# The last sweep of a graph kernel: one block of each half at once, every fourth pair looked up by 0/1 matrices

**Trace summary.** How to read it: one execution, slowest core, us unless ns; L and a number is a source line. 1 busy time by engine, 2 the same in 40 slices (tenths; PEclk the granted TensorE clock), 3 DMA queues, 4 the chain that set the end, 5 groups by cost and what they waited for, 6 DMA issues and landing times. The chain is left out here.

```text
span 6743.0 us, 74852 instructions
## 1 busy us (share of the span) xinstructions
PE 3794.4 (56%) x18032; PEld 1937.9 (29%) x18032; DVE 3270.7 (49%) x4344; ACT 735.0 (11%) x1348; POOL 4517.7 (67%) x4719
## 2 busy tenths in 40 slices
PE   5676685778752222222222224676777364999996
PEld 2343342444431111111111112222222252333332
DVE  6878874777731111121111112344444686666664
ACT  0000001000010000001000001011111121222221
POOL 5556554777747777776777774677777235777776
PEclk9888886888865555555555555555555585555555
DMA  5454332444423333323333333444454293444443
GB/s 113 114 143 119 90 99 50 90 88 87 90 54 66 66 66 66 66 58 69 67 66 66 66 66 90 125 122 125 127 130 128 68 301 104 111 111 110 111 110 86
DMA packets 785013, 655.10 MB, mean 97 GB/s; under 512 B 330540, under 2 KB 698987, under 8 KB 780785
## 3 DMA queue, kind: packets, MB, share of 16 engines
q0 software_dynamic: 176192, 192.52, 17.6%
q1 hardware_dynamic: 329605, 239.87, 12.9%
q10 hardware_dynamic: 279092, 221.24, 9.9%
HBM read 405.76 MB, written 247.02 MB: 97 GB/s over the span
## 5 line engine op out<-in xcount | busy, mean ns | idle before, releaser
L980 POOL DMA_INDIRECT G<-tab_d,idx x2768 | 2657.7, 960 | 1210.9 <-issue 889.2
L706 POOL DMA_INDIRECT G<-tab_d,idx x1616 | 1544.4, 956 | 520.3 <-issue 488.0
L1054 DVE TENSOR_SCALAR work<-ps,node_no 125x1024 bf16<-125x1024 int16 x1450 | 975.0, 741 | 348.5 <-PE ps L995 346.0
L1012 PE MATMUL ps<-ident,GS 128*128 128x128 f32 x808 | 219.6, 427 | 1588.1 <-DVE GS L1072 1588.1
L995 PE MATMUL ps<-work,node_tiles 125*64 125x512 bf16 x8700 | 1044.8, 406 | 0.0
L1072 DVE TENSOR_TENSOR GS<-G,scal 128x256 f32<-128x256 f32 x404 | 155.1, 425 | 1634.4 <-DMA G<-tab_d,idx 1634.4
L995 PEld LDWEIGHTS ps<-work,node_tiles 125*64 125x64 bf16 x8700 | 509.0, 117 | 525.8 <-issue 128.9
L1102 ACT ACTIVATE O<-ps 128x512 f32<-128x512 f32 x404 | 241.2, 597 | 3584.7 <-PE ps L1021 3549.2
L1012 PEld LDWEIGHTS ps<-ident,GS 128*128 128x128 f32 x808 | 144.4, 217 | 1664.4 <-issue 1600.2
L730 PE MATMUL ps<-ident,G 128*76 128x128 f32 (+1 forms) x1616 | 417.3, 413 | 332.7 <-DMA G<-tab_d,idx 279.0
L1021 PE MATMUL ps<-ident,run 128*128 128x128 f32 x1616 | 396.7, 390 | 328.0 <-DVE run L1086 299.7
(11 more groups left out here) (268 smaller groups left out, 2536.7 us busy)
## 6 DMA issues: line engine op xcount, KB each, us to landing
scan_d<-O ACTq DMA_DIRECT2D x505, 256.0 KB
G<-tab_d,idx POOLq DMA_INDIRECT x4384
work<-spread_d SPq DMA_DIRECT2D x404, 152.0 KB
hold<-hold_d SPq DMA_DIRECT2D x404, 128.0 KB
spread_d<-PC ACTq DMA_DIRECT2D x28, 1152.0 KB
msg_d<-G ACTq DMA_DIRECT2D x202, 128.0 KB, 2.3
G<-msg_d SPq DMA_DIRECT2D x101, 256.0 KB, 7.7
scan_d<-O ACTq DMA_DIRECT2D x202, 128.0 KB
```

Source lines behind the costliest of these rows:

```text
L706: g.indirect_dma_start(G[:, u, c, 0:width], None, table, bass.IndirectOffsetOnAxis(ap=idx[:, u // GRP, q:q + 1], axis=0)).then_inc(gathere ...
L980: g.indirect_dma_start(GP[:, slot(u), c, h, :], None, table, bass.IndirectOffsetOnAxis(ap=idx[:, u // 2 % 3, q:q + 1], axis=0)).then_inc(g ...
L1012: last = pe.transpose(ps[u % 2][:, c:BLK:CPB], src[:, c, :, :].rearrange("p h f -> p (h f)"), ident[:, :])
L1054: ins = v.tensor_scalar(onehot[:, c % OHR, k, :], src_ps.bitcast(I16), node_no[0:NP, n:n + 1], None, ALU.is_equal)
```

**Old kernel.**

- time, median of 3 runs: 6743.24 us (6742.54 to 6745.36)
- profiled execution: 6744.67 us
- its span: 6743.0 us
- TensorE busy over the span: 3794.4 us (56%)
- VectorE busy: 3270.7 us (49%)
- ScalarE busy: 735.0 us (11%)
- GpSimd busy: 4517.7 us (67%)
- last sweep, first to last W2 matmul: 5695.2 to 6698.4 us
- TensorE busy from 6000 to 6300 us, granted clock: 274.88 us, 0.50
- VectorE busy in the same 300 us: 187.84 us
- GpSimd busy in the same 300 us: 226.85 us

**Reference program.**

```python
def _L3_gnn_ref(x, W1, b1, W2, b2, edge_index):
    src, dst = (edge_index[0], edge_index[1])
    xi = x[dst]
    xj = x[src]
    m = jnp.concatenate([xi, xj - xi], axis=-1)
    h = jax.nn.relu(m @ W1.T + b1)
    e = h @ W2.T + b2
    agg = jax.ops.segment_max(e, dst, num_segments=x.shape[0])
    return jnp.where(jnp.isneginf(agg), jnp.float32(0.0), agg)
...
    h = jnp.maximum(_layernorm(x, axis=-1), 0.0)
    x = x + _L3_gnn_ref(h, L3_gnn_W1, L3_gnn_b1, L3_gnn_W2, L3_gnn_b2, edge_index)
```

**Modification.** The last sweep gets a function of its own, `sweep_max`. It takes 101 pairs of blocks, one from each half of the edges, on 128 partitions (64 features of each half). W2 stands twice on the diagonal of a 128 x 128 matrix `w3d`, with zeros elsewhere. The rows of the destinations are turned by a plain matmul for each half and each quarter of the block, eight for a pair, into one PSUM bank. Every fourth pair is looked up as in `sweep_pairs`, from a bf16 split of the table in `PB`; the other three are gathered, eight gathers a pair. VectorE builds the comparisons of a lookup one group of five per pair ahead of it, and the last two groups directly ahead of it. TensorE starts on a pair two pairs ahead. Since the halves run side by side, the destination's row that reaches across the middle is worked out beforehand (`held_init`), and the maximum across the middle is merged at the end. The parts that do this work:

```diff
+        spread2 = spread_d[0:NBP * BLK, :].rearrange("(h b p c) f -> b p h (c f)", h=2, p=128, c=CPB)
+        EX2 = PC[:, 0:1824].rearrange("p (s h w) -> p s h w", s=3, h=2)
+        caps = PC[:, 1824:3360].bitcast(BF16).rearrange("p (s e) -> p s e", e=BLK)
+        held2 = PC[:, 3360:4384].rearrange("p (s e) -> p s e", e=BLK)
+        sums = PC[:, 4384:5920].rearrange("p (s e) -> p s e", e=BLK)
+        held_init = small[D:2 * D, 7, 8:9]
...
+        def sweep_max(table, idx_dram, look, every, pieces):
+            per, full = BODY, 16 * 2 * CPB
+            is_look = lambda u: u % every == every - 1
+            fetched = [u for u in range(per) if not is_look(u)]
+            slot = lambda u: fetched.index(u % per)
+            n_look = per // every
...
+                @block.tensor
+                def _(pe):
+                    def turn_spread(i, u):
+                        s = spread_in[u % 3]
+                        wait_for(pe, s, landed(s, i, u, 3))
+                        gated(pe, held_up, through(held_up, i, u))
+                        for c in range(CPB):
+                            for h in range(2):
+                                last = pe.matmul(ps[3][h * D:(h + 1) * D, c:BLK:CPB], EX2[:, u % 3, h, c * RW:c * RW + D],
+                                                 ident[:, :], start=True, stop=True)
+                        last.then_inc(heldt, 1)
+                    def look_up(i, u):
+                        for c in range(CHUNKS):
+                            wait_for(pe, onehot_up, group(onehot_up, i, u // every, c, CHUNKS))
+                            for k in range(CHUNK):
+                                for t in range(3):
+                                    for h in range(2):
+                                        last = pe.matmul(ps[u % 2][h * D:(h + 1) * D, :], pieces[:, c * CHUNK + k, t, :],
+                                                         onehot[:, c % OHR, k, h * BLK:(h + 1) * BLK],
+                                                         start=c + k + t == 0, stop=c + k + t == CHUNKS + CHUNK)
+                            last.then_inc(turned_ if c == CHUNKS - 1 else looked, 1)
+                    def turn(i, u):
+                        gated(pe, joined, through(joined, i, u - 1))
+                        if is_look(u):
+                            look_up(i, u)
+                            return
+                        s = gathered[slot(u)]
+                        gated(pe, s, landed(s, i, u, per, full))
+                        for c in range(CPB):
+                            last = pe.transpose(ps[u % 2][:, c:BLK:CPB], GP[:, slot(u), c].rearrange("p h f -> p (h f)"), ident[:, :])
+                        last.then_inc(turned_, 1)
+                    def turn_back(i, u):
+                        wait_for(pe, scanned, through(scanned, i, u + 1))
+                        gated(pe, copied, through(copied, i, u - 1))
+                        for c in range(CPB):
+                            last = pe.transpose(ps[6 + u % 2][:, c * 128:(c + 1) * 128], run[:, u % 2, c:BLK:CPB], ident[:, :])
+                        last.then_inc(backt, 1)
+                    def body(i, u, left):
+                        wait_for(pe, relued, through(relued, i, u + 1))
+                        gated(pe, scanned, through(scanned, i, u - 1))
+                        pe.matmul(ps[4 + u % 2][:, :], w3d[:, :], sums[:, u % 3, :], start=True, stop=True).then_inc(mixed, 1)
+                        if left > 1:
+                            turn_spread(i, u + 2)
+                            turn(i, u + 2)
+                        if not first(i, u):
+                            turn_back(i, u - 1)
+                        if not left:
+                            turn_back(i, u)
...
+                @block.vector
+                def _(v):
+                    L = dve_line
+                    L.step(v, v.memset(run[:, :, :], -BIG))
+                    L.step(v, v.memset(held2, 0.0))
+                    L.step(v, v.tensor_copy(held2[D:2 * D, 1, BLK - 1:BLK], held_init))
...
+                    def match(i, u, c):
+                        l = u // every
+                        if c == 0:
+                            wait_for(v, src_in[l], landed(src_in[l], i, l, n_look, 16, n_look))
+                            wait_for(v, onehot_up, group(onehot_up, i, l - 1, CHUNKS - 1, CHUNKS))
+                            v.tensor_copy(src_ps, src_rows[l].bitcast(F32)).then_inc(src_up, 1)
+                            wait_for(v, src_up, group(src_up, i, l, 0, 1))
+                        if c == 1:
+                            wait_for(v, turned_, through(turned_, i, u + 1 - every))
+                        elif c != 2:
+                            lo, co = (l - 1, OHR) if c == 0 else (l, c - OHR)
+                            wait_for(v, looked, group(looked, i, lo, co, CHUNKS - 1))
+                        for k in range(CHUNK):
+                            n = c * CHUNK + k
+                            ins = v.tensor_scalar(onehot[:, c % OHR, k, :], src_ps.bitcast(I16), node_no[0:NP, n:n + 1], None, ALU.is_equal)
+                        ins.then_inc(onehot_up, 1)
+                    def match_ahead(i, u, left):
+                        away = every - 1 - u % every or every
+                        if left >= away:
+                            j = u + away
+                            for c in {1: range(every - 1, CHUNKS)}.get(away, (every - away,)):
+                                match(i + j // per, j % per, c)
+                    def spread_over(i, u):
+                        s = flag_in[u % FLAGS]
+                        wait_for(v, s, landed(s, i, u, FLAGS, 32))
+                        wait_for(v, heldt, through(heldt, i, u + 1))
+                        wait_for(v, held_up, through(held_up, i, u))
+                        wait_for(v, joined, through(joined, i, u - 1))
+                        v.tensor_tensor_scan(held2[:, u % 2, :], hold[:, u % FLAGS, :], ps[3][:, :],
+                                             held2[:, (u + 1) % 2, BLK - 1:BLK], ALU.mult, ALU.add).then_inc(held_up, 1)
+                    def join(i, u):
+                        wait_for(v, turned_, through(turned_, i, u + 1))
+                        wait_for(v, held_up, through(held_up, i, u + 1))
+                        wait_for(v, mixed, through(mixed, i, u - 2))
+                        v.tensor_tensor(sums[:, u % 3, :], ps[u % 2][:, :], held2[:, u % 2, :], ALU.add).then_inc(joined, 1)
+                    def reduce_runs(i, u):
+                        wait_for(v, mixed, through(mixed, i, u + 1))
+                        wait_for(v, scanned, through(scanned, i, u))
+                        wait_for(v, backt, through(backt, i, u - 1))
+                        v.tensor_tensor_scan(run[:, u % 2, :], caps[:, u % FLAGS, :], ps[4 + u % 2][:, :],
+                                             run[:, (u + 1) % 2, BLK - 1:BLK], ALU.min, ALU.max).then_inc(scanned, 1)
+                    def body(i, u, left):
+                        match_ahead(i, u, left)
+                        if not first(i, u):
+                            reduce_runs(i, u - 1)
+                        if left:
+                            spread_over(i, u + 1)
+                            join(i, u + 1)
+                        else:
+                            reduce_runs(i, u)
+                    spread_over(0, 0)
+                    split(1)
+                    split(2)
+                    v.wait_ge(split_act, sent[split_act.num] + 3)
+                    match(0, every - 1, 0)
+                    join(0, 0)
+                    all_blocks(v, body, count=HALF)
+                @block.scalar
+                def _(a):
+                    def relu(i, u):
+                        wait_for(a, joined, through(joined, i, u + 1))
+                        a.activation(sums[:, u % 3, :], sums[:, u % 3, :], ACT.Relu).then_inc(relued, 1)
...
+                    for n in range(3):
+                        if n:
+                            a.wait_ge(split_dve, sent[split_dve.num] + n)
+                        a.copy(pieces[:, :, n, :], remainder if n else look).then_inc(split_act, 1)
+                    relu(0, 0)
+                    all_blocks(a, body, count=HALF)
...
-            L.step(v, v.tensor_copy(w3bt[:, :], ps[4][0:D, 4 * D:5 * D]))
+            for h in range(2):
+                half = slice(h * D, (h + 1) * D)
+                L.step(v, v.tensor_copy(w3d[half, half], ps[4][half, 4 * D:5 * D]))
...
+                pe.wait_ge(rr_up, at(rr_up, QUADS))
+                pe.wait_ge(turn_act, at(turn_act, QUADS))
+                for k in range(NK):
+                    last = pe.matmul(ps[0][D:2 * D, 0:1], rrows[:, k, 0:D], straddle[:, k:k + 1], start=k == 0, stop=k == NK - 1)
+                last.then_inc(across_up, 1)
...
-        sweep("max", tab_d, A["src_it"])
```

(145 more changed lines are left out.)

27 lines of the change are left out of this document (6 added, 21 removed).

**Outcome.** Faster: a run takes 0.6% less time than it did.

The changed kernel takes 6704.15 us (median of 4 runs, 6697.78 to 6710.15; the profiled one is the slowest of them) against 6744.3 us before (6742.54 to 6745.68). The ratio is 0.994, with a 95% interval of 0.9923 to 0.9958. The change makes the kernel faster by 40 us, where 44 us slower had been forecast.

A forecast was written before the change was run, and what follows sets the result against it. A loop of VectorE and TensorE was to bound the last sweep: 41.1 us a group, 25.25 groups 1,038 us, plus 8 for the split and 3 for the merge, 1,049 against 1,005; forecast 6787 us, range 6715 to 6845.

The forecast's parts named there:

- The pace before: Last sweep before the change: GpSimd's gathers set the pace, four a block, 4.98 us a block, 39.8 us per eight blocks.
- What sets the new pace: Last sweep after the change: no engine alone, but the order of VectorE and TensorE, a 41.1 us loop against 39.8.
- VectorE, three rounds of joins, comparisons and scans: VectorE's part of the loop between two lookups: join 0.7 us, then rounds of 7.3, 6.6 and 5.9 us.
- turning the looked-up pair's destination rows: TensorE ahead of the lookup: eight plain matmuls put at 2.6 us, between 4.2 us and an overlap of the halves.
- lookup: TensorE's lookup of every fourth pair in the last sweep, 17.2 us of the loop.
- signals: Signals within the loop of VectorE and TensorE, about 0.8 us per group of four pairs.
- the strongest way to faster: Denser work keeps TensorE at full clock: lookup 16 us, destination rows 1, group 38.3, kernel 6716; faster by over 0.2%: 0.15.
- the extra work ahead of the first join: Start of the last sweep: the split of the table ahead of the first join adds about 8 us.

The follow-up runs named there:

- run 128*128: Not a follow-up run: in the profile row of L1163, kernel before, `run` is an operand of a TensorE matmul, printed beside the size 128*128; no time of its own.

**Why the prediction was wrong.**

**The main cause of the outcome.** Every fourth pair looked up spares 8 of 32 gathers. With all pairs gathered on 128 partitions the kernel took 6747.7 us, level with the kernel before (ratio 1.0005), so the pairing bought nothing by itself and the lookups bought the 40 us. The gathers of four pairs now need 24 x 1.245 = 30 us, but a loop of VectorE and TensorE takes 37.5 us; against 39.8 us before, 2.3 us of the 10 us spared remain. Between the first and the last scan of maxima the sweep became 64 us shorter (some 58 us by this in 25 groups, the rest because 201 blocks lay between them before and 100 pairs now). A longer start took back 20 us and the end 4.

**The pace before.** The prediction said that GpSimd's gathers, 4 x 1.245 us a block, pace the sweep. Right: with the same number of gathers and half the work on VectorE and TensorE the time did not move.

**What sets the new pace.** It said that the order of both engines does and no engine's total: the lookup waits behind the scan of the pair before, and the join of the looked-up pair waits for the lookup. Right. With that scan moved to the head of VectorE's round, and nothing else, the kernel took 6661.87 us, and with 5.4 us a group of hidden comparisons left out 6704.29 us, no change.

**The failed step: the durations of the loop's TensorE terms.** The prediction added up the loop, one group of four pairs, to 41.1 us, above the 39.8 of before, and so forecast 6787 us; measured were 37.49 us a group and 6704.15 us.

| term | predicted | measured |
|---|---|---|
| VectorE, three rounds of joins, comparisons and scans | 20.5 | 20.0 |
| turning the looked-up pair's destination rows | 2.6 | 0.9 |
| lookup | 17.2 | 16.4 |
| signals | 0.8 | 0.15 |

Over some 25 groups the 3.6 us are 91 us; without this miss the forecast would have been a gain. It has two sources. Some 1.6 us are TensorE's clock: the turning was estimated from rows at half clock, and the lookup was copied from a sweep in which it begins at half clock, while the granted clock of the last sweep rose from 0.50 to 0.91 and 22 of the 25 lookups began at full clock. From the start of the turning to that of the lookup 0.90 us pass at the full clock and 1.73 at the half, and the lookup took 16.4 us instead of 17.2. The other 2.0 us are terms that were too large at either clock: 0.9 of the turning, as the matmuls of the two halves run side by side, 0.65 for signals that cost next to nothing, and 0.5 on VectorE.

The clock is enough to decide whether the change gains. In the changed kernel a group whose turning and lookup fell on the half clock took 40.05 us (turning 1.98, lookup 18.24), a usual one 37.49 (1.09 and 16.39). Had all 25 been like the first, the kernel would by that have been 64 us longer, an estimate, and slower than before. With the two halves' matmuls ordered one half after the other the half clock met the lookup more often (a group shown took 40.88 us, a usual one of that kernel 37.95), and the kernel took 6736.84 us.

The prediction named the full clock as the strongest way to faster (a group 38.3 us, 6716 us) and gave it too small a chance; its sum kept rows with the half clock in them for the turning and the lookup. The old sweep was busy on TensorE for 275 of 300 us at that clock, and the new one is busy for 242 at 0.91, so a busy share alone did not tell the clock.

Why the clock rose is open. "TensorE: Matmul & The Clock Gate" in the Trainium skill, in its part on PE-mode transpose, says that the full clock does not engage for work in transpose mode, which does not count as activity in the way matmuls do. The last sweep by itself would fit: with 12 transposes and one W2 matmul a block it stayed at 0.50, and with plain matmuls in place of the destination rows' transposes and no lookups it was at 0.68. But the kernel before has another stage, around 5400 to 5600 us, in which TensorE does nothing but what the source writes as transposes, and there the granted clock was 0.78 and 0.88:

```profile
L1163 PE MATMUL ps<-ident,run 128*128 128x128 f32 x368 | 78.6, 348 | 67.7 <-ACT O L1202 49.4 <-DVE run L1191 16.5 <-issue 1.6
L1153 PE MATMUL ps<-ident,GS 128*128 128x128 f32 x360 | 69.1, 326 | 0.2
```

```profile
5400.00:5500.00 100.00, 67.15 (x360) 56.09 (x360) 84.82 (x136) 26.84 (x46) 35.32 (x45) 0.78 1.11 301
5500.00:5600.00 100.00, 63.69 (x371) 52.62 (x369) 85.44 (x137) 29.08 (x49) 32.19 (x41) 0.88 1.02 282
```

So transposes alone did not hold the clock down here, and the measurement decides against that reason. No run changed the kind of matmul or its shape alone.

The same page's part on packing small matmuls says that matmuls on different columns of the array run at the same time. The reordering agrees: 1.09 us with the halves alternating, 1.58 us with them one after the other.

**The start.** The prediction put the extra work ahead of the first join at 8 us for the split of the table; the sweep's start became 20 us longer. Of these 7.3 us are a later arrival of the first destination rows (18.3 us after the last scatter instead of 11.0), which it did not count. The other 12.5 us lie between the first turning and the first scan of maxima: the split takes 6.9 us there, and the copy and three groups of comparisons of the first lookup, 3.4 us each, stand ahead of that scan too and were not counted in the start. Both misses worked against the gain.

**What to carry to other kernels.**

When work is taken off the engine that paces, write down the loop of waits that is next, and take each of its terms at both clock levels of TensorE: here a group took 37.5 us where the lookup met the full clock and 40.05 where it met the half, on either side of the 39.8 us that it had to beat. Look also for an instruction that the other engine waits for and that could stand at the head of the round: here one scan moved ahead of the comparisons gave 42 us more, as much as the whole change. Comparisons that run beside a lookup were free, and halving the work of engines that did not pace gave nothing.

**What the hardware showed that was not expected.**

- The granted clock went up while TensorE's busy share went down: 0.50 at 275 us busy of 300 before, 0.91 at 242 after, and 0.68 at 422 of 947 with all pairs gathered.
- In the changed kernel the clock fell for about one round in the group shown, the round ahead of the last before the lookup (1.97 us for a turning against 1.09), where nothing waits for TensorE. With each turning 0.5 us longer, by the order of its matmuls alone, the fall met the lookup in nine of 24 groups, at 1.3 to 3.1 us each, instead of two at 2.6 and 2.8. 0.5 us on the path thus cost 33 us in 25 groups, not 12.
- Sixteen fp32 matmul instructions on 64 columns took 1.58 us at full clock with the halves one after the other, only 45% more than the 1.09 us of alternating, as the second half begins before the first is through.
- In the kernel before, a stage with transposes alone on TensorE, busy for 67 and 64 us of 100, was granted 0.78 and 0.88, while the last sweep, busy for 275 of 300, stayed at 0.50.
